# Residual bias on GpSimd, token column written ahead, two pairs loaded before the last stores, and the experts' gate by tanh

**Profile.** The page is one execution under the profiler, slowest core; times in us unless marked ns, Lnnn a source line. Parts: engine busy times, 40 slices in busy tenths (PEclk is TensorE's granted clock), DMA queues, the critical chain, the costliest instruction groups (busy, mean ns, idle before and its releaser), DMA issues. The chain is left out here.

```text
span 326.7 us, 6523 instructions
## 1 busy us (share of the span) xinstructions
PE 270.1 (83%) x1507; PEld 228.9 (70%) x1508; DVE 234.7 (72%) x674; ACT 132.0 (40%) x271; POOL 144.1 (44%) x212
## 2 busy tenths in 40 slices
PE   0348999997999987440399999999999999749996
PEld 0326988986989976430278888787777777549996
DVE  4934476886778568565158888887888888747994
ACT  1332667644575473340222233233232333335671
POOL 0007469698788788778313233323233233310000
PEclk9995999999999999655579999999999999958999
DMA  6575375265433801799124444464443543699722
GB/s 196 172 266 195 123 242 160 73 210 169 151 125 95 313 17 65 235 390 305 57 91 134 161 161 134 156 224 142 150 161 120 170 141 117 205 410 385 273 76 69
DMA packets 32882, 57.49 MB, mean 176 GB/s; under 512 B 4766, under 2 KB 23982, under 8 KB 32622
## 3 DMA queue, kind: packets, MB, share of 16 engines
q1 hardware_dynamic: 24256, 39.76, 37.2%
q0 software_dynamic: 4656, 14.46, 11.7%
q10 hardware_dynamic: 3950, 3.04, 3.2%
HBM read 38.45 MB, written 20.63 MB: 181 GB/s over the span
## 5 line engine op out<-in xcount | busy, mean ns | idle before, releaser
L1249 PE MATMUL bank<-w_hi,xT 128*128 x312 | 108.4, 411 | 1.4 <-DVE xT L1009 1.4
L701 POOL DMA_INDIRECT by_token<-work x39 | 38.5, 986 | 94.3 <-DVE work L1007 85.6
L1249 PEld LDWEIGHTS bank<-w_hi,xT 128*128 128x128 f32 x312 | 59.7, 191 | 16.0 <-issue 3.0
L1249 PE MATMUL bank<-w_lo,xT 128*128 x156 | 62.7, 402 | 0.0
L570 ACT ACTIVATE e_b<-e_b 128x512 f32<-128x512 f32 x39 | 24.7, 632 | 86.1 <-DVE e_b L1017 86.1
L1109 PE MATMUL both<-gray_r,front_w 128*128 128x512 f32 x144 | 42.1, 442 | 16.6 <-DVE gray_r L761 16.6
L637 POOL TENSOR_TENSOR w_lo<-w_raw,w_hi 128x256 fp32r<-128x256 f32 x64 | 49.1, 801 | 0.0
L1109 PEld LDWEIGHTS both<-gray_r,front_w 128*128 128x128 f32 x144 | 29.3, 213 | 22.9 <-issue 12.9
L1017 DVE TENSOR_TENSOR e_b<-bank,b_all 128x512 f32<-128x512 f32 x39 | 27.0, 691 | 12.5 <-issue 8.9
L1249 PEld LDWEIGHTS bank<-w_lo,xT 128*128 128x128 f32 x156 | 30.0, 192 | 5.4
L1024 DVE TENSOR_TENSOR work<-e_a,e_b 128x512 f32<-128x512 f32 x39 | 27.0, 693 | 8.4 <-DMA by_token<-work 3.3
(11 more groups left out here) (146 smaller groups left out, 459.0 us busy)
## 6 DMA issues: line engine op xcount, KB each, us to landing
w_raw<-w1T SPq DMA_DIRECT2D x16, 512.0 KB, 4.5
pair<-by_token SPq DMA_DIRECT2D x16, 512.0 KB, 6.2
shared<-x SPq DMA_DIRECT2D x8, 768.0 KB, 6.7
e_in<-rows_in SPq DMA_DIRECT2D x38, 129.0 KB, 2.1
b_all<-b SPq DMA_DIRECT2D x8, 512.0 KB, 8.8
resid<-work SPq DMA_DIRECT2D x8, 256.0 KB, 3.7
work<-resid SPq DMA_DIRECT2D x16, 128.0 KB, 2.4
out<-result ACTq DMA_DIRECT2D x16, 128.0 KB, 1.7
```

Of the source, the lines that this page charges most:

```text
L701: pool.indirect_dma_start(by_token, bass.IndirectOffsetOnAxis(ap=e_row[:, j:j + 1], axis=0), e_out[:, j % 2, :], None).then_inc(e_stored[j ...
L1249: last = pe.matmul(ps[:, :], xT_e[:, p, g, k, :], (w1_hi, w1_lo)[f][:, ds(off + k * 2 * H + col, H)], start=(n == 0), stop=(n == 3 * KD - 1))
```

**Starting point.**

| | before |
|---|---|
| median of 3 runs (lowest to highest) | 327.05 us (326.79 to 331.16) |
| the profiled execution: its time, and its span | 328.77 us, 326.7 us |
| granted TensorE clock, mean | 0.916 |
| busy: PE, DVE, ACT, POOL | 270.1, 234.7, 132.0, 144.1 us |
| PE busy in 60 to 106 us, 138 to 180, 180 to 230, 280 to 296 | 44.25 of 46, 22.72 of 42, 50.00 of 50, 9.81 of 16 us |
| granted clock in the same stretches | 1.00, 0.66, 1.00, 0.70 |
| first load of the middle stage's rows; first pair load | 156.91 us, 280.28 us |

**Reference program.**

```python
topk_val, topk_idx = jax.lax.top_k(softmax(x @ Wg.T), 2)
topk_val = topk_val / (topk_val.sum(axis=-1, keepdims=True) + 1e-9)
for e in range(8):
    h = x @ W1[e].T + b1[e]            # 256 -> 1024
    a, b = jnp.split(h, 2, axis=-1)
    g = a * sigmoid(b)
    out = out + (g @ Wo.T + bo) * comb[..., e:e + 1]
h = h + out                            # (out is over the normalised h)
```

**Patch.** The bias term is no longer added by VectorE. GpSimd multiplies bo by the sum of weights into a scratch tile (the mask's place) and adds it to the residual in two halves a tile: tiles 0 to 7 between stores of the middle stage, tiles 8 to 15 after the last store. All residual rows are stored as soon as they are made. GpSimd writes the token numbers behind a normalised image right after that image's deviation is made, not ahead of the scatter. In the middle stage, VectorE takes the low part before the row numbers and loads its two bias registers ahead of two tiles; ScalarE makes tanh(b/2) in place of sigmoid(b), VectorE makes (tanh + 1) * a, and the weights are halved. The written call that ran a sigmoid ahead of the stage is gone. Two pairs are loaded when the stores of the real tiles are in; the other fourteen wait for all 39 stores.

```diff
     ident = cst[:, C_ID:C_ID + P]
+    bias_part = cst[:, C_MASK:C_MASK + P]
...
         for s in range(STEPS):
-            if s - 3 in range(IMAGES - 4):
+            if live(s - 3):
                 sp.wait_ge(S["h2_made"], 2 * (s - 2))
                 store_residual(s - 3)
...
             if s == IMAGES + 1:
                 sp.wait_ge(scattered[(NX - 1) % NX], 64 * scatters(NX - 1))
                 load_b1(range(EXPERTS - 1, EXPERTS))
-            if s >= IMAGES:
-                sp.wait_ge(S["res_made"], 2 * (s - IMAGES + 1))
-                store_residual(s - 4)
...
         sp.wait_ge(S["counts_made"], 1)
-        sp.wait_ge(S["res_made"], 8)
-        store_residual(IMAGES - 1)
         for n in range(4):
             sp.wait_ge(res_stored[n], 16 * IMAGES // 4)
...
         for p in range(2):
             sp.wait_ge(e_stored[p], counts[p])
         for t in range(TILES):
-            if t == LAST // (TOP * H):
+            if t == 2:
+                for p in range(2):
+                    sp.wait_ge(e_stored[p], 16 * ((MAX_TILES + 1 - p) // 2))
                 sp.wait_ge(S["e_a_done"], MAX_TILES)
             if t >= NB:
                 sp.wait_ge(c_loaded[t % NB], 16 * (t // NB))
@@ -554,9 +552,6 @@
...
         first_rows(act, 1)
 
-        act.wait_ge(S["srec_made"], IMAGES)
-        act.activation(ssum[:, :], nsmax[:, :], ACT.Sigmoid)
...
         def e_sigmoid(j, p):
             act.wait_ge(S["e_b_made"], j + 1)
-            act.activation(e_b[:, p], e_b[:, p], ACT.Sigmoid).then_inc(S["e_sig_made"], 1)
+            act.activation(e_b[:, p], e_b[:, p], ACT.Tanh, scale=0.5).then_inc(S["e_sig_made"], 1)
...
         def scatter(u):
-            nonlocal steps
-            pool.wait_ge(S["xn2_made"], u + 1)
-            pool.tensor_copy(xn2[u % NX][:, :, D + 1], cst[:, C_TOKEN + 2 * u:C_TOKEN + 2 * u + 2]).then_inc(S["pool_step"], 1)
-            steps += 1
-            pool.wait_ge(S["pool_step"], steps)
+            pool.wait_ge(S["tokens_set"], u + 1)
             pool.wait_ge(S["places_made"], u + 1)
             for t in range(2):
                 for k in range(TOP):
@@ -672,12 +663,19 @@
...
+        def set_tokens(u):
+
+            if u >= NX:
+                pool.wait_ge(scattered[u % NX], 64 * (u // NX))
+            pool.tensor_copy(xn2[u % NX][:, :, D + 1], cst[:, C_TOKEN + 2 * u:C_TOKEN + 2 * u + 2]).then_inc(S["tokens_set"], 1)
+
         for s in range(IMAGES):
             if live(s - 4):
                 scatter(s - 4)
             inverse_deviation(0, s, "mv1_made", "rstd1_made")
             if live(s - 2):
                 inverse_deviation(1, s - 2, "mv2_made", "rstd2_made")
+                set_tokens(s - 2)
             for c in SPLIT_AT[s]:
                 split_low(c)
...
@@ -685,15 +683,28 @@
         u = IMAGES - 1
         scatter(u - 3)
         inverse_deviation(1, u - 1, "mv2_made", "rstd2_made")
+        set_tokens(u - 1)
         split_low(CHUNKS - 4)
         scatter(u - 2)
         inverse_deviation(1, u, "mv2_made", "rstd2_made")
+        set_tokens(u)
         split_low(CHUNKS - 3)
         scatter(u - 1)
         scatter(u)
         split_low(CHUNKS - 2)
         split_low(CHUNKS - 1)
...
+        def c_bias(t):
+
+            for half in range(2):
+                if t or half:
+                    pool.wait_ge(S["c_biased"], 2 * t + half)
+                pool.tensor_scalar(bias_part, bo_all[:, half * P:(half + 1) * P], wsum[:, t:t + 1], None, ALU.mult)\
+                    .then_inc(S["c_bias_part"], 1)
+                pool.wait_ge(S["c_bias_part"], 2 * t + half + 1)
+                row = res_in[:, t * D + half * P:t * D + (half + 1) * P]
+                pool.tensor_tensor(row, row, bias_part, ALU.add).then_inc(S["c_biased"], 1)
 
         for j in range(MAX_TILES):
             pool.wait_ge(S["e_row_made"], j + 1)
@@ -701,6 +712,15 @@
             pool.indirect_dma_start(
                 by_token, bass.IndirectOffsetOnAxis(ap=e_row[:, j:j + 1], axis=0),
                 e_out[:, j % 2, :], None).then_inc(e_stored[j % 2], 16)
+            if j == MAX_TILES - 1 - TILES:
+                pool.wait_ge(S["wsum_made"], IMAGES)
+                pool.wait_ge(S["small_in"], 80)
+                pool.wait_ge(S["c_res"], 16 * TILES // 2)
+            if j >= MAX_TILES - 1 - TILES and (MAX_TILES - 1 - j) % 2 == 0 and j < MAX_TILES - 1:
+                c_bias((j - (MAX_TILES - 1 - TILES)) // 2)
+        pool.wait_ge(S["c_res_late"], 16 * TILES // 2)
+        for t in range(TILES // 2, TILES):
+            c_bias(t)
...
-            mark(dve.tensor_tensor(weights_at(u), gexp[:, :, 0:TOP], pairs(den, TOP), ALU.mult))
+            mark(dve.scalar_tensor_tensor(weights_at(u), gexp[:, :, 0:TOP], 0.5, pairs(den, TOP), ALU.mult, ALU.mult))
             dve.tensor_tensor(wsum[:, 2 * u:2 * u + 2], gtop[:, :], den[:, :], ALU.mult).then_inc(S["wsum_made"], 1)
...
-        def add_bias(u):
-
-            dve.wait_ge(S["wsum_made"], u + 1)
-            dve.wait_ge(S["small_in"], 80)
-            dve.wait_ge(S["xn2_made"], u + 1)
-            h = h_all[:, u % 4]
-            for t in range(2):
-                dve.scalar_tensor_tensor(h[:, t], bo_all[:, :], wsum[:, 2 * u + t:2 * u + t + 1], h[:, t], ALU.mult, ALU.add)\
-                   .then_inc(S["res_made"], 1)
...
-            if s == IMAGES:
-                add_bias(IMAGES - 4)
             if gated and not new:
...
                     topk_places(s - 3)
-                    if s < STEPS - 1:
-                        add_bias(s - 3)
...
         dve.tensor_copy(pad_i[:, :], pad_f[:, :]).then_inc(S["pads_set"], 1)
-        add_bias(IMAGES - 1)
         step(dve.tensor_scalar(tiles_i[:, 1], tiles_i[:, 0], P.bit_length() - 1, None, ALU.logical_shift_right))
...
         def e_low(j, p):
+            at = ds(j, 1)
             dve.wait_ge(S["e_hi"], j + 1)
-            at = ds(j, 1)
+            dve.tensor_tensor(xT_e[:, p, 1], ps_et[p][:, 0:KD * P].rearrange("p (k n) -> p k n", k=KD),
+                              xT_e[:, p, 0].bitcast(F32), ALU.subtract).then_inc(S["e_split"], 1)
             dve.scalar_tensor_tensor(e_row[:, at], e_in[:, p, D:D + 1], tile_e[:, at], e_in[:, p, D + 1:D + 2],
                                      ALU.not_equal, ALU.add).then_inc(S["e_row_made"], 1)
-            dve.tensor_tensor(xT_e[:, p, 1], ps_et[p][:, 0:KD * P].rearrange("p (k n) -> p k n", k=KD),
-                              xT_e[:, p, 0].bitcast(F32), ALU.subtract).then_inc(S["e_split"], 1)
-
-        def e_gate(j, p, stored, first=False):
-            off = dve.value_load(tab_b[0:1, ds(j, 1)], min_val=0, max_val=(EXPERTS - 1) * 2 * H)
+
+        def e_gate(j, p, off, stored, first=False):
             dve.wait_ge(S["e_b_done"], j + 1)
             if not first:
                 dve.wait_ge(S["e_out_made"], j - 1)
...
             dve.wait_ge(S["e_sig_made"], j + 1)
             if not first:
                 dve.wait_ge(e_stored[p], stored)
-            dve.tensor_tensor(e_out[:, p], e_a[:, p], e_b[:, p], ALU.mult).then_inc(S["e_out_made"], 1)
+            dve.scalar_tensor_tensor(e_out[:, p], e_b[:, p], 1.0, e_a[:, p], ALU.add, ALU.mult).then_inc(S["e_out_made"], 1)
...
+        def bias_at(j):
+
+            return dve.value_load(tab_b[0:1, ds(j, 1)], min_val=0, max_val=(EXPERTS - 1) * 2 * H)
...
         def two_tiles(i):
+            off = [bias_at(2 * i + p) for p in range(2)]
             e_low(2 * i + 1, 1)
-            e_gate(2 * i, 0, 16 * i)
+            e_gate(2 * i, 0, off[0], 16 * i)
             e_low(2 * i + 2, 0)
-            e_gate(2 * i + 1, 1, 16 * i)
...
-        def c_bias(t):
-
-            row = res_in[:, ds(t * D, D)]
-            dve.scalar_tensor_tensor(row, bo_all[:, :], wsum[:, ds(t, 1)], row, ALU.mult, ALU.add).then_inc(S["c_biased"], 1)
...
-        LATER = 2 * (IMAGES - 4)
-        FROM = MAX_TILES // 2 - 1 - LATER
-        with dve.Fori(1, FROM) as i:
+            e_gate(2 * i + 1, 1, off[1], 16 * i)
+
+        with dve.Fori(1, MAX_TILES // 2 - 1) as i:
             two_tiles(i)
-        dve.wait_ge(S["wsum_made"], IMAGES)
-        dve.wait_ge(S["small_in"], 80)
-        dve.wait_ge(S["c_res"], 16 * LATER)
-        with dve.Fori(FROM, FROM + LATER) as i:
-            two_tiles(i)
-            c_bias(i - FROM)
 
...
         def c_result(t, b, turn, first=False):
 
             dve.wait_ge(S["c_y"], t + 1)
+            dve.wait_ge(S["c_biased"], 2 * t + 2)
             if not first:
                 dve.wait_ge(c_stored[b], turn - 16)
             dve.tensor_tensor(result[:, b], ps_y[b % 2][:, 0:D], res_in[:, ds(t * D, D)], ALU.add).then_inc(S["c_out"], 1)
 
-        dve.wait_ge(S["c_biased"], LATER)
-        dve.wait_ge(S["c_res_late"], 16 * TILES // 2)
```

(37 more changed lines are left out.)

**After the run.** Change in run time: +2.1%.

| | before | after |
|---|---|---|
| median (runs) | 327.94 us (4) | 335.77 us (4) |
| ratio, 95% interval | 1 | 1.0212 (1.0113 to 1.0311) |
| span of the profiled execution | 326.7 us | 334.7 us |
| busy PE, DVE, ACT, POOL | 270.1, 234.7, 132.0, 144.1 us | 276.9, 225.1, 131.3, 184.6 us |
| start to the first addition of e_b | 164.71 us | 162.80 us |

The changed kernel is slower, by 8.0 us in the profiled executions. The last three lines cut the span by VectorE's addition of the bias to b, once a tile, and say where: the way into the middle stage is 1.9 us shorter, the middle stage 8.0 longer, the last stage 1.9 longer. Of the 1.9 us on the way in, 0.3 were there already when the score matmuls of the earlier trace rows began (127.52 us against 127.79).

What follows compares the result with a forecast made beforehand. The prediction took TensorE, busy without a gap, to bound the expert loop. It summed 327.05 - 1.8 - 0.6 - 1.8 + 0.5 = 323.3 us, between 320.2 and 326.2.

Steps and rivals of the forecast that it cites:

- The way to the experts' rows: VectorE and GpSimd chain to the last scatters, about 127 to 157 us: removing bias pair and token copies gains 1.8 us.
- The middle stage: Expert loop, taken as bound by TensorE: taking bias, register loads and row computation out of VectorE's way, and tanh, gains 0.6 us.
- What lay beside it: Expert loop apart from the register loads: bias and row computation out of VectorE's way, and tanh, within the same 0.6 us.
- The last stage: End of kernel: VectorE's last gate loses its 3.30 us wait for a store's buffer; 1.8 us kept, pair 2's data near 293.
- the 0.5 us that the prediction took off: Loss from GpSimd's 64 bias operations, half in the last stage, slowing VectorE's weighted sum: 0.5 us.
- The way to a slower kernel that it named: Last stage: GpSimd's bias delays the last stores and doubles VectorE's sums over eight tiles, some 6 us against 4, giving 329 us.

**Why the prediction was wrong.**

The main cause of the 8 us is the pair of register loads on VectorE that the change put together at the head of the middle stage's loop. They leave VectorE idle 1.3 us per two tiles, 22.7 us in all, where two loads in two places left 8.9 in the kernel before. With the loads alone put back, the changed kernel took 324.8 us instead of 335.8, and its middle stage 116.0 instead of 126.3; with the moved loads alone, the old kernel took 340.4 us instead of 327.5.

- **The way to the experts' rows: right.** The prediction gave 1.8 us for the bias pair taken from before the masking and for the token copies. The first row load came 1.7 us earlier, the first e_b addition 1.9. Counted from the attention's score matmuls ahead of that masking, which themselves began 0.3 us earlier, the way to that addition took 35.28 us and not 36.92: 1.6 us. The masking moved 1.4 us against these matmuls, close to the 1.5 forecast.
- **The middle stage: the step that failed.** The prediction took TensorE, "busy without a gap", for the bound, and counted the moved register loads among gains of 0.6 us in all. Their place was given no cost. But VectorE takes 2.62 us a tile where no register load stands in between (the spacing from the first e_b addition of a pair to the second in the changed kernel, with up to 0.27 us of waiting for ScalarE in it), 5.24 a pair; the pair took 6.04. That is an estimated slack of 0.8 us, of which the register loads in their own places already took 0.43 us, before the first tile of a pair. Moved together they leave 1.35 us: 5.24 and 1.35 make 6.6 us, and 6.6 is what a pair took in the first two thirds of the loop. The bound went from TensorE to VectorE: 16 pairs grew by 0.52 us in the mean, 8.2 us, and the pairs at the ends gave 0.3 back, which makes the 8.0. The busy share could not show it: TensorE's was 50.00 us of 50 before and 49.48 after, with 8% fewer matmuls begun.
- **What lay beside it was worth more than forecast.** With the loads in their old places the middle stage took 116.0 us, 2.3 less than before, where 0.6 was forecast. The bias had cost VectorE 0.48 us in each pair of the second half, and the pairs there took 6.2 to 6.3 us and not 6.04: that is about half of the 2.3. Another 0.9 us is the first pair (7.72 us before, 6.78 then), which no run explains. GpSimd's bias operations cost this stage nothing as long as the loads are in their old places: without them it took 115.9 us. In the changed kernel, where VectorE has no slack left, that is open: from 243 us on, with GpSimd's bias running beside them, five pairs took 6.84 us in the mean against 6.61 ahead of it, some 1.2 us together. With the two loads behind the first low part, still together, the same pairs took 6.53 and 6.58, so the bias alone does not make the difference.
- **The last stage: the sign was wrong.** The prediction saw 3.3 us of waiting at the last gate go, and kept 1.8 of them against a later third pair. It had the time of that pair nearly right: 10.0 us behind the last e_b addition forecast (293 us), 10.4 measured. What it left out is that the second tile waits for it too. The wait did go and the first product came 1.7 us sooner, counted from that addition, but the second was no sooner at all and the third 0.6 us later: ScalarE takes the third pair before the second tile's high part, and the third pair waited for all stores (295.15 us) and for 4.33 us of transfer. With the loads put back, the old rule for the pair loads took 322.2 us and the new one 324.8. From the third product to the last, the changed kernel took 25.7 us and the old one 24.4; GpSimd's bias is 0.5 us of that by the run without it, about the 0.5 us that the prediction took off.
- **The way to a slower kernel that it named was not the one that came.** It named GpSimd's bias delaying the last stores and doubling VectorE's sums, 329 us. Leaving that bias out made the last stage of the kernel with the loads put back 1.9 us longer, not shorter, because two pair loads then got in front of a store. The weighted sum took 777 ns in the mean in the last stage, against 749 before.

What stays open: about 0.3 us of the 1.35 us that two loads leave (two loads of the same value left 1.05); whether GpSimd's bias adds to the cost of the moved loads; and the parts of the gate by tanh and of the row numbers behind the low part, which were not run alone.

**What to carry to other kernels.**

In a loop whose engines are nearly in balance, work out each engine's own time for one turn, from the spacing of its instructions where it waits for little, and not from busy shares; an engine with a slack of 0.8 us in 6 is a bound as soon as a change costs it more. A register load takes queue time of its engine that no busy share shows: here two together left 1.35 us of idle time in either of two places in the loop, and one behind each low part and row number mostly 0.47 us or less. Spread such loads, one behind each stretch of queued work, and look for "issue" in the idle column. A rule on when loads start is to be read together with the stores that stand in the same queues, and with the order in which each engine takes its waits.

**What the runs showed of the hardware.**

A further load of a register from a table in SBUF held VectorE up by 0.5 to 0.7 us, by the run with each load doubled. The Trainium skill, "DMA: Bandwidth & Descriptors", section "Latency and other measured facts", gives about 600 ns as the floor of a `tensor_load`. The size is the same, but the page does not say whether it means a load of this kind, and no run here shows it.

GpSimd or VectorE took longer where VectorE read two operands from SBUF while GpSimd read from it. In the changed kernel GpSimd's multiplication took 0.60 us by itself and 1.14 beside VectorE's gate; VectorE's row number took 0.48 us beside GpSimd's addition and 0.21 in most other turns:

```profile
281.24 1.14 POOL L703 TENSOR_SCALAR cst<-bo_all,wsum 128x128 f32<-128x128 f32 x1
...
281.28 0.70 DVE L1028 SCALAR_TENSOR_TENSOR work<-e_b,e_a 128x512 f32<-128x512 f32 x1 [0.17 <-ACT e_b L565]
...
283.81 0.60 POOL L703 TENSOR_SCALAR cst<-bo_all,wsum 128x128 f32<-128x128 f32 x1
```

```profile
263.27 0.48 DVE L1014 SCALAR_TENSOR_TENSOR work<-e_in,work 128x1 f32 x1
263.28 0.45 POOL L707 TENSOR_TENSOR work<-work,cst 128x128 f32<-128x128 f32 x1
...
266.16 0.21 DVE L1014 SCALAR_TENSOR_TENSOR work<-e_in,work 128x1 f32 x1
```

The Trainium skill, "SBUF — State Buffer", section "Who interferes with whom", says that a VectorE instruction with two SBUF inputs contends with a GpSimd instruction that reads SBUF, and that issue order decides who waits. On the contention these rows agree. On the order they do not settle it: the operation shown as starting first, by 0.04 and 0.01 us, is the one that took longer. Each time it was a matter of some tenths of a microsecond.
